# Turning unit 0's input ahead of the last output product, in an adaptive layer norm block with a gated recurrence and a mixture of experts

### Which function is being tuned?

```python
h = layernorm(x) * (1 + ca) + sa              # x: 4 x 2048 x 256, f32
x = x + ga * recurrence(h)                    # input product, two gates, scan over time, output product
h = layernorm(x) * (1 + cb) + sb
# mixture of experts: each of 8 experts takes its 512 rows of highest probability, of each of 4 batches
probs = softmax(h @ gate_w)                   # "scores" are h @ gate_w
g, m  = top_k(probs over the rows, 512)
y     = gelu(h[m] @ w1[e]) @ w2[e]            # 256 -> 1024 -> 256
x     = x + gb * bf16(sum of g * y at rows m)
```

### What does the change do?

On TensorE unit 0's turning now stands in front of the last group's output product, the last group's x1 is turned after the first tile of unit 0's first layer, its scores are made before the fourth tile (they were before the second), and ten spins are left out. On VectorE the scores of the group before and the low part of unit 0's input are made before the last group's x1 and its statistics. On ScalarE the copy of the last group's turned x1 moves behind the second tile's hidden values.

```diff
--- before.py
+++ after.py
@@ -1187,7 +1187,6 @@
                     turned_rows(u)
                     work = splits_in(u)
                     if u == 0:
-                        keep_x1T(NG - 1)
                         split_hi(1, 0)
                     for n, q in work[:4] if u > 1 else work[:2] if u else []:
                         split_hi(n, q)
@@ -1208,6 +1207,7 @@
                         normalise(u + 1)
                     for m in range(KH):
                         if u == 0 and m == 2:
+                            keep_x1T(NG - 1)
                             split_hi(1, 1)
                         if u == 0 and m == 6:
                             normalise(1)
@@ -1635,13 +1635,13 @@
                 slots_of(dve, 1)
                 for half in range(2):
                     places_of(dve, 1, half)
-                add_rows(NG - 1)
-                stats2(NG - 1)
                 keep_scores(NG - 2)
-                keep_list(dve, 1)
-                split_lo(0, 2)
                 rows_lo(0)
                 keep_gates(0)
+                add_rows(NG - 1)
+                keep_list(dve, 1)
+                stats2(NG - 1)
+                split_lo(0, 2)
                 split_lo(0, 3)
                 slots_of(dve, 2)
                 places_of(dve, 2, 0)
@@ -1954,6 +1954,8 @@
                     pe.wait_ge(f_ws, 4 * n + 2)
                     for m in range(KH):
                         if u == 0 and m == 1:
+                            turn_x1(NG - 1)
+                        if u == 0 and m == 3:
                             score(NG - 1)
                         if v and u < EARLY and m == (5 if u == 0 or late else 2):
                             make_list(pe, v)
@@ -2052,11 +2054,9 @@
                 turn_x1(NG - 2)
                 spin(psA, 6)
                 score(NG - 2)
+                turn(0)
                 project(NG - 1)
-                turn(0)
                 make_list(pe, 1)
-                turn_x1(NG - 1)
-                spin(psO, 10)
                 for u in range(NU):
                     if 1 <= u <= EARLY:
                         turn(u)
```

### Where does the old version spend its time?

One profiled execution on the slowest core, in us unless ns is written; L12 is line 12 of the kernel. 1 busy time (PEld: TensorE's weight loads), 2 busy tenths in 40 slices (PEclk: granted clock), 3 DMA queues, 4 the chain that ended last, 5 costly groups with the idle time before them and its releaser, 6 DMA issues.

```text
span 1068.8 us, 18744 instructions
## 1 busy us (share of the span) xinstructions
PE 1038.3 (97%) x6942; PEld 920.6 (86%) x6942; DVE 727.7 (68%) x1680; ACT 791.6 (74%) x1238; POOL 459.8 (43%) x422
## 2 busy tenths in 40 slices
PE   7989999999998999999999999999999999999998
PEld 6778888888877888899999999999999999998897
DVE  5588999998878888975445565455555544557746
ACT  3758888888577878777777776677777677777773
POOL 2034323323344444445554445554444555444474
PEclk8999999999999999999999999999999999999999
DMA  8065767443239454456333424545335344266863
GB/s 262 0 139 163 230 180 159 120 81 79 64 111 128 124 160 121 120 127 160 55 55 85 120 41 88 146 90 137 59 81 139 56 118 78 51 191 194 288 176 121
DMA packets 96891, 130.85 MB, mean 122 GB/s; under 512 B 17312, under 2 KB 82464, under 8 KB 95776
## 3 DMA queue, kind: packets, MB, share of 16 engines
q1 hardware_dynamic: 62960, 84.11, 25.0%
q0 software_dynamic: 33024, 44.75, 23.8%
q10 hardware_dynamic: 816, 0.79, 0.2%
HBM read 78.96 MB, written 42.27 MB: 113 GB/s over the span
## 4 chain that ended last, share of the span: by engine, by line
PE 81%; DVE 8%; ACT 6%; issue 4%; DMA 0%; POOL 0%; DVEq 0%; ACTq 0%; POOLq 0%
PE psum L1970 32%; PE psum L1940 29%; PE psum L1758 8%; PE psum L1866 4%; PE psum L1914 2%; PE psum L1777 2%; PE psum L1888 1%; DVE st L1244 1%; PE psum L431 1%; DVE w_raw L1497 1%; DVE hs L1308 1%; DVE hit L217 1%; PE psum L1811 1%; DVE x L1320 1%; ACT tx L1081 1%
## 5 line engine op out<-in xcount | busy, mean ns | idle before, releaser
L1970 PE MATMUL psum<-xT,w 128*128 128x512 f32 x1536 | 365.3, 395 | 1.8 <-DVE xT L1534 1.3
L1940 PE MATMUL psum<-w,hidT 128*128 128x256 f32 x3072 | 358.8, 277 | 1.3 <-DVE hidT L1547 1.3
L1940 PEld LDWEIGHTS psum<-w,hidT 128*128 128x128 f32 x3072 | 355.4, 188 | 3.7 <-DVE hidT L1547 1.7
L963 POOL DMA_INDIRECT ffn_rows<-rows_y,idx_cur x120 | 215.0, 1792 | 306.0 <-issue 248.3
L1970 PEld LDWEIGHTS psum<-xT,w 128*128 128x128 f32 x1536 | 284.3, 188 | 62.9 <-DVE xT L1534 1.7
L1547 DVE TENSOR_TENSOR hidT<-hf,hidT 128x512 fp32r<-128x512 f32 x256 | 176.0, 691 | 188.9 <-ACT hidT L1221 188.6
L1217 ACT ACTIVATE hf<-psum 128x512 f32<-128x512 f32 x256 | 152.9, 597 | 75.5 <-PE psum L1970 54.9
L453 POOL DMA_INDIRECT rows_in<-x_rows,idx_cur x128 | 131.4, 1027 | 85.9 <-DVE idx_cur L424 50.3
L1221 ACT ACTIVATE hidT<-hf 128x512 fp32r<-128x512 f32 x256 | 161.8, 632 | 8.2
L1119 ACT ACTIVATE rows_y<-psum,g_cur 128x256 f32<-128x256 f32 x124 | 51.9, 470 | 84.8 <-PE psum L1940 84.8
L413 DVE TENSOR_TENSOR place<-row_id,slot_u 128x1024 bf16<-128x1024 bf16 x64 | 76.3, 1222 | 1.1
(11 more groups left out here) (209 smaller groups left out, 1231.6 us busy)
## 6 DMA issues: line engine op xcount, KB each, us to landing
w_raw<-in_L_ffn_w SPq DMA_DIRECT2D x30, 1024.0 KB, 6.4
x_rows<-x SPq DMA_DIRECT2D x16, 516.0 KB, 4.0
x_buf<-in_L_attn_x SPq DMA_DIRECT2D x16, 512.0 KB, 6.1
ffn_rows<-scratch SPq DMA_DIRECT2D x8, 1024.0 KB, 8.0
x_buf<-bias_bc POOLq DMA_DIRECT2D x16, 512.0 KB, 7.7
scratch<-x_rows SPq DMA_DIRECT2D x12, 512.0 KB, 7.9
out_x<-scratch SPq DMA_DIRECT2D x12, 512.0 KB, 7.5
w_raw<-ffn_rows SPq DMA_DIRECT2D x12, 512.0 KB, 6.5
```

Source lines behind the costliest of these rows:

```text
L963: pool.indirect_dma_start(acc_dram[b], bass.IndirectOffsetOnAxis(ap=idx_cur[u % 4][:, t:t + 1], axis=0), rows_y[u % 2][:, t, :], None, com ...
L1940: ins = pe.matmul(y_tile(u, t), hidT[qs][:, k, t * P:(t + 1) * P], w2_s[n % 2][qm][:, k, :], start=(x_ == 0), stop=(x_ == len(terms) - 1))
L1970: ins = pe.matmul(h_bank(u, m), w1_s[n % 2][qs][:, k, m * P:(m + 1) * P], xT[qm][:, k, :], start=(x_ == 0), stop=(x_ == len(terms) - 1))
```

### What were the times without the change?

| | before |
|---|---|
| median of 3 runs | 1069.47 us (1069.01 to 1070.56) |
| the profiled execution | 1070.55 us, span 1068.8 us |
| TensorE busy, share of the span | 97% |
| ScalarE, VectorE, GpSimd busy | 74%, 68%, 43% |
| mean granted TensorE clock | 0.994 of full |
| chain of waits, by engine | TensorE 81%, VectorE 8%, ScalarE 6%, issue 4% |

### Did it help?

New time over old: 1.0036, so close to no change.

| | before | after |
|---|---|---|
| median | 1070.01 us (1068.61 to 1070.97, 8 runs) | 1073.30 us (1072.66 to 1075.48, 8 runs) |
| ratio, 95% interval | | 1.0036 [1.0027, 1.0045] |
| profiled execution, span | 1070.55 us, 1068.8 us | 1074.46 us, 1072.7 us |
| mean granted TensorE clock | 0.994 | 0.989 |

The account below looks back on a forecast made before the run. TensorE's chain through the serial hand-over to the experts was taken to bound the time. 0.4 us gained against 1.7 us lost to the clock gives 1.3 us slower, taken as +1.0: 1070.5 us, range 1068.0 to 1073.0.

Parts of the forecast that it names:

- The work in front of the first layer: Unit 0's turning ahead of the last output product: its first layer starts near 298.2 instead of 300.50, 2.3 us earlier.
- The work inside the first layer: In unit 0's first layer: x1's turning, 1.09 us, moves in, and scores at the fourth tile stall about 0.9 us.
- new order at full clock: Whole hand-over to the experts if the clock holds: the fifth tile at 307.7 instead of 308.12, 0.4 us gained.
- The clock in front of the first layer: After 1.9 us idle ahead of turning and output product: one more stretch at 1.2 GHz, some 1.7 us later.
- The clock inside the first layer: At the fourth tile's scores in unit 0's first layer: only about 0.9 us of stall, no low stretch counted.
- The way to the other side: At the hand-over: clock holds and the stall for x1's copy goes, 2 us gained, 1067.4 us; chance of faster 0.08.

### Why the prediction had the direction right and the size wrong

**The main cause.** The change leaves TensorE quiet in two places of the hand-over to the experts, and in the trace a stretch at 0.50 of the clock (1.2 GHz) goes with each. The first place is 1.81 us idle after the scores of the last group but one, for the normalisation of unit 0's rows: the clock fell inside it, and unit 0's turning took 1.97 us instead of 1.04 and the last output product 5.74 us instead of 3.70. The second place is 0.89 us idle, then the last group's scores of 1.95 us, inside unit 0's first layer: the clock fell behind them, and the next two tiles took 4.58 us instead of 3.0. Filling both places with twelve products that nobody reads, and changing nothing else, took the changed kernel from 1073.30 to 1069.31 us; filling the second alone took it to 1071.66, the first alone to 1071.32. So the clock costs the time, and not the order of the work.

This agrees with the Trainium skill, page "TensorE: Matmul & The Clock Gate", section "What's actually happening": the slow clock is the default state, and activity is what releases it. The filled places agree with the second half: with products in them the clock stayed at 1.00. That the slow clock is the state by default no run here shows.

**What was forecast.** The prediction had 1070.5 us, 1.0 us more than the kernel before, in a range from 1068.0 to 1073.0, and gave 0.22 to a slower kernel and 0.70 to a time within 0.2%. Measured were 3.3 us more and 1073.30 us, above the range. The direction and the mechanism, a low clock after a quiet place, were right; two terms of the sum failed: the price of the first low stretch was too small, and the second low stretch was missing.

**The work in front of the first layer: right.** The prediction had the first layer 2.3 us earlier if the clock held. Counted from the start of the scores of the last group but one, which precede all that was moved, it starts after 8.80 us with both quiet places filled, and after 11.42 us in the kernel before: 2.6 us earlier. In the changed kernel nothing of it is left (11.40 us).

**The work inside the first layer: right.** It foresaw x1's turning in the layer (1.04 us measured) and about 0.9 us of waiting for ScalarE's copy of x1 (0.89 us measured). From the first tile to the short list product (16 products of eight columns) ahead of the sixth: 9.14 us before, 10.86 us with both places filled, 1.7 us more; the forecast, 2.3 us gained ahead of the layer and 0.4 in all, implies 1.9. The forecast for the new order at full clock was 0.4 us gained; 0.9 us were measured (1069.31 against 1070.23).

**The clock in front of the first layer: right in kind, mis-sized.** The prediction put a price of 1.7 us on one low stretch, as long as the one of 3.4 us that the trace before showed near 285. It lasted 6.9 us (292.2 to 299.1) and lay over the whole of the turning and most of the output product. From the start of unit 0's turning to the short list product behind the output product the changed kernel took 7.34 us, the one with both places filled 4.39 us: 2.95 us lost, not 1.7.

**The clock inside the first layer: missed.** The sum had the 0.9 us of waiting as a wait only. It stands next to the scores, 1.95 us of products of eight columns, and behind the two came a second stretch at 0.50, of 3.4 us. Its price: 12.39 us from the first tile to the list product, against 10.86 us with both places filled, so 1.5 us. With only this place filled, by four products that nobody reads, the second stretch was gone and the time 1.6 us lower.

The sum with measured terms: -0.90 (new order at full clock) + 2.95 + 1.53 = 3.58 us; 0.35 us comes off again, since with the places filled the turning started 0.17 us later after the scores and the first layer 0.18 us later after the list product. That gives 3.23 us, what the hand-over grew by in the traces. The prediction's, -0.4 + 1.7 = 1.3, taken down to +1.0, was short by the second stretch and by the length of the first. It also took 0.3 us off for the chance that the clock held, and in both traces of the new order that were taken without products in the first quiet place the clock fell there.

**The way to the other side.** The prediction named 1067.4 us, 2 us gained, if the clock held and the wait for x1's copy went too; its own terms, 0.4 and 0.9 us, add up to 1.3 us. With both places filled the clock held and the kernel took 1069.31 us; the wait was still there, under the filling.

**Two readings of the trace before.** The prediction let the low stretch end at 288.2, but the window from 288 to 289 was at 0.80, which puts the end at 288.4. It took 0.47 us ahead of the fifth tile for waiting; that is idle time of the weight loads, and the products themselves ran without a gap from the second tile to the fifth (6.10 us). Neither matters beside the two terms.

**What the removed products had been doing.** The kernel before without its ten products that nobody reads, in the old order, took 1075.45 us against 1070.23: they were worth 5.2 us. Without them the clock was at half for 13.7 us of the hand-over. The change took them out together with the idle time that they filled, and opened two new quiet places with no such products.

Left open: why filling only the first place gave two groups of times, near 1068.7 and near 1072.0 us. The one trace, of the faster group, shows the clock held inside the first layer. A low stretch there in the others was not seen, and at 1.5 us it would make up only half of the 3.3 us between the groups. Left open too is what decides how long a low stretch lasts.

### To carry to other kernels

When work is reordered around a serial hand-over, list the places where TensorE waits or does only narrow products, and ask for each what dense work follows, since that is what runs at half clock. Products that nobody reads belong to a place in the order, not to a kernel: when the work moves, the filling has to be moved with it. A wait that looks like 0.9 us beside narrow products can cost 1.5 us more, and a reordering should be judged with its quiet places filled before it is judged at all.

### What did the runs show of the hardware?

- The low stretches had no one length: 3.4 us (before, to 288.4), 6.9 us (after) and 13.7 us (the old order without its filling). The longest began in idle time, and in it came waits and products of eight columns; the shortest, before, was filled with turning and dense products.
- A fall can come after little idle time, or none. In both traces of the new order without a fill ahead of unit 0's turning the clock fell inside the idle time of 1.8 to 2.0 us behind scores. After 0.89 us of idle time and scores it fell in one trace and not in another of the same work. In the kernel before it fell at 285.0 although TensorE was busy throughout; from about 282.1 to 284.1 it had done only products of eight columns. Also there, 1.29 us of idle time, one tile of the first layer and then scores of 1.85 us at 301.99 brought none.
- In the low stretches the time of products roughly doubled with dense ones (turning 1.04 to 1.97 us), and with narrow ones too: the scores took 3.42 us instead of 1.85.
- Single executions differ ahead of the change, where all these kernels are alike: the earlier scores started between 287.79 and 289.35 us. In the six traces their order is that in which a low stretch near the start of the kernel ended, between 23.8 and 26.0 us. That the one causes the other was not tested.
